# Softmax weights left undivided, with a column of ones beside the x tiles, parameter loads moved to another queue, and a new order at the end of the first half

## The diff under test

- The exponentials are no longer divided. `softmax_norm` is gone, `softmax_exp` writes no sums, and `turn_probs` waits for the exponentials.
- Each tile row in `xring` is 772 elements long instead of 768; column 768 is set to one, once. DMAs and the elementwise passes use columns 0 to 767 (`x_in`). The matmuls of half 1 take 385 columns instead of 384, so that column 384 of `feat_ps`'s half 1 becomes the sum of a sample's exponentials.
- `copy_rows` on DVE takes the reciprocal of that column (128 x 1) and multiplies while it copies; ACT's copy waits for the reciprocal and multiplies too.
- The twelve parameter DMAs are issued by POOL, after the first two tiles are scored.
- In rounds 0 to 15 ACT places the probabilities after the fifth tile instead of the seventh, DVE takes the maximum after the second tile instead of the third, and the scores are turned before the last quarter of `add_features` instead of in its middle (in round 14 still in the middle). In round 15 ACT takes the exponentials one tile sooner, and places after the fourth tile.
- At the end of the first half DVE takes the maximum ahead of the parameters. Both engines copy the rows ahead of the tiles of round 16, of which one stands before and two behind the feature groups. The turned features of a chunk-0 block use the upper two buffers of `z_ps`. Slot 0 waits for the first group only, slot 1 for the second.
- In the slots ACT places probabilities ahead of the first tile instead of behind it.
- `pick` is gone: the matmul reads `sel`'s column with a stride of zero.

```diff
-        PICK_SLOT = {unit_of(c, "c", q, 0): (c, q) for c in range(NCH) for q in range(E)}
+        GATE_SLOT = {unit_of(c, "c", q, 1): (c, q) for c in range(NCH) for q in range(E)}
-        xring = sb("xring", [P, RING_ROUNDS, CG, 2, DM])
+        xring = sb("xring", [P, RING_ROUNDS, CG, 2, DM + 4])
+        x_in = xring[:, :, :, :, 0:DM]
...
-            return (z_ps if b < CB else feat_ps)[:, g, 0:KU * P]
+            return z_ps[:, ZB - 2 + g, 0:KU * P] if b < CB else feat_ps[:, g, 0:KU * P]
...                                                        # sync
-            (the twelve parameter DMAs, after sp.wait_ge(zeroed, 1))
...                                                        # gpsimd
+            pool.wait_ge(zeroed, 1)
+            pool.wait_ge(scored, 2)
+            (the same twelve DMAs)
...                                                        # scalar
-                                                bias=neg_max[:, r % 2, h:h + 1], accum_out=expsum[:, h:h + 1])
+                                                bias=neg_max[:, r % 2, h:h + 1])
...
-                act.wait_ge(feat_added, (b + 1) * BLOCK_ROUNDS)
-                nc.scalar.activation(rows[:, 0:DM // 2], feat_ps[:, 0, 0:DM // 2], ACT.Copy).then_inc(rows_a, 1)
+                act.wait_ge(norm_ready, b + 1)
+                nc.scalar.activation(rows[:, 0:DM // 2], feat_ps[:, 0, 0:DM // 2], ACT.Copy,
+                                     scale=norm[:, :]).then_inc(rows_a, 1)
...
             for r in range(FIRST_ROUNDS):
-                sum_rows(r, range(0, 4))
+                at = 3 if r == FIRST_ROUNDS - 1 else 4
+                sum_rows(r, range(0, at))
                 if r:
                     softmax_exp(r - 1)
-                sum_rows(r, range(4, 5))
+                sum_rows(r, range(at, at + 1))
+                if r:
+                    place_probs(r - 1)
+                sum_rows(r, range(at + 1, at + 2))
                 if r == BLOCK_ROUNDS + 1:
                     copy_rows(0)
-                sum_rows(r, range(5, 7))
-                if r:
-                    place_probs(r - 1)
-                sum_rows(r, range(7, ROUND_TILES))
+                sum_rows(r, range(at + 2, ROUND_TILES))
...
             split_hi(1)
-            sum_rows(FIRST_ROUNDS, to_score(0))
             copy_rows(1)
+            sum_rows(FIRST_ROUNDS, to_score(0)[:1])
             for g in range(2):
                 features_hi(1, g)
+            sum_rows(FIRST_ROUNDS, to_score(0)[1:])
...                                                        # vector
+            nc.vector.memset(xring[:, :, :, :, DM:DM + 1], 1.0).then_inc(ones_set, 1)
...
-            def softmax_norm(r):
-                (reciprocal of expsum, then prob times it)
...
                 dve.wait_ge(feat_added, (b + 1) * BLOCK_ROUNDS)
-                nc.vector.tensor_copy(rows[:, DM // 2:DM], feat_ps[:, 1, 0:DM // 2]).then_inc(rows_b, 1)
+                if b:
+                    dve.wait_ge(rows_a, b)
+                nc.vector.reciprocal(norm[:, :], feat_ps[:, 1, DM // 2:DM // 2 + 1]).then_inc(norm_ready, 1)
+                dve.wait_ge(norm_ready, b + 1)
+                nc.vector.tensor_scalar(rows[:, DM // 2:DM], feat_ps[:, 1, 0:DM // 2], norm[:, :], None,
+                                        ALU.mult).then_inc(rows_b, 1)
...
             mask_scores(FIRST_ROUNDS - 1)
+            softmax_max(FIRST_ROUNDS - 1)
+            copy_head_params()
             set_params()
-            softmax_max(FIRST_ROUNDS - 1)
-            softmax_norm(FIRST_ROUNDS - 1)
             split_lo(0)
             split_lo(1)
-            score_tiles(FIRST_ROUNDS, to_score(0))
             copy_rows(1)
+            score_tiles(FIRST_ROUNDS, to_score(0)[:1])
             for g in range(2):
                 features_lo(1, g)
+            score_tiles(FIRST_ROUNDS, to_score(0)[1:])
...                                                        # tensor
-                            last = nc.tensor.matmul(feat_ps[32 * j:32 * j + 32, half, 0:DM // 2],
+                            last = nc.tensor.matmul(feat_ps[32 * j:32 * j + 32, half, 0:DM // 2 + half],
...
-                pe.wait_ge(pick_ready, n + 1)
-                nc.tensor.matmul(gate_bc, pick[:, :], gateT[:, :], start=True, stop=True).then_inc(gate_bc_ready, 1)
+                nc.tensor.matmul(gate_bc, sel[:, q:q + 1].to_broadcast([P, P]), gateT[:, :], start=True, stop=True).then_inc(gate_bc_ready, 1)
...
-                if s in (gate_at(c) for c in range(NCH)):
-                    pe.wait_ge(feat_ready, 2 * CB * (UNITS[s][0] + 1))
+                for c in range(NCH):
+                    if s - gate_at(c) in (0, 1):
+                        pe.wait_ge(feat_ready, 2 * CB * (c + 1) - 1 + s - gate_at(c))
```

More of the change, by code:

```diff
@@ L196, in rec_kernel @@
         head_is = sb("head_is", [P, NBLK, H])
-        sel = sb("sel", [P, E])
-        pick = sb("pick", [P, P], F32R)
+        sel = sb("sel", [P, E], F32R)
         gl = sb("gl", [P, CB, E])
@@ L349, in load_round @@
                     b, rb = divmod(r, BLOCK_ROUNDS)
-                    sp.dma_start(xring[:, r % RING_ROUNDS, j, :, :],
+                    sp.dma_start(x_in[:, r % RING_ROUNDS, j, :, :],
                                  x_v[b, rb, :, j, :, :]).then_inc(x_loaded[r % RING_ROUNDS][j], 16)
[L353 to L367, removed]
+            for r in range(ROUNDS):
                 load_round(r)
@@ L379, in _ @@
                                     base=0, pattern=[[-1, P]], channel_multiplier=1).then_inc(ident_ready, 1)
+            pool.wait_ge(zeroed, 1)
+            pool.wait_ge(scored, 2)
+            for a, at, src in ((0, 0, eb1), (0, N1, bn1_g), (0, 2 * N1, eb2), (1, 0, bn1_b), (1, N1, bn2_g),
+                               (1, N1 + N2, bn2_b), (1, N1 + 2 * N2, gb1)):
+                src = src.rearrange("e (m p) -> (e m) p", p=P)
+                pool.dma_start(prm_rows[at:at + src.shape[0], a, :], src).then_inc(prm_loaded, 16)
+            pool.dma_start(D_i.bitcast(I32), D.rearrange("(b p) -> b p", p=P)).then_inc(prm_loaded, 16)
+            pool.dma_start(gW2_rows, gW2.rearrange("h (m p) e -> (h m) (p e)", p=P)).then_inc(prm_loaded, 16)
+            pool.dma_start(hW_rows, hW.rearrange("h (m p) c -> (h m) (p c)", p=P)).then_inc(prm_loaded, 16)
+            pool.dma_start(gb2_bc[:, :, :], gb2.partition_broadcast(P)).then_inc(prm_loaded, 16)
+            pool.dma_start(hb_bc[:, :, :], hb.partition_broadcast(P)).then_inc(prm_loaded, 16)
             for u in range(SLOTS):
@@ L433, in sum_rows @@
                         act.wait_ge(mask_ready, r - 1)
-                    nc.scalar.activation(copy_out[:, t % 2, :], xring[:, r % RING_ROUNDS, j, i, :], ACT.Copy,
+                    nc.scalar.activation(copy_out[:, t % 2, :], x_in[:, r % RING_ROUNDS, j, i, :], ACT.Copy,
                                          accum_out=rowsum[:, r % 2, t:t + 1]).then_inc(summed, 1)
@@ L631, in score_tiles @@
                     nc.vector.tensor_tensor_reduce(
[L632 removed]
+                        out=prod_out[:, t % 2, :], in0=x_in[:, r % RING_ROUNDS, j, i, :], in1=aw_bc[:, :], scale=1.0,
                         scalar=0.0, op0=ALU.mult, op1=ALU.add, accum_out=score[:, r % 2, t:t + 1]).then_inc(scored, 1)
@@ L808, in _ @@
                     mask_scores(r - 1)
-                score_tiles(r, range(1, 3))
+                score_tiles(r, range(1, 2))
                 if r:
                     softmax_max(r - 1)
+                score_tiles(r, range(2, 3))
                 if r == BLOCK_ROUNDS + 2:
@@ L849, in _ @@
                     softmax_max(r - 1)
-                if third == 2 and FIRST_ROUNDS < r <= ROUNDS:
-                    softmax_norm(r - 1)
                 for c, q, half in H1_SLOT.get(s, ()):
@@ L922, in turn_probs, with add_features @@
             def turn_probs(r):
-                pe.wait_ge(prob_ready, r + 1)
+                pe.wait_ge(exp_ready, r + 1)
                 nc.tensor.transpose(soft_ps[:, P:2 * P], prob[:, :, :].rearrange("t h l -> t (h l)"),
                                     ident[:, :]).then_inc(prob_turned, 1)
-            def add_features(r, between=None):
+            def add_features(r, between=None, turn_at=(1, 0)):
                 pe.wait_ge(pwin_ready, r + 1)
@@ L936, in add_features @@
                 for i in range(2):
-                    if i and between is not None:
-                        turn_scores(between)
                     at = WIN - (4 * in_block + 2 * i)
                     for half in range(2):
+                        if between is not None and (i, half) == turn_at:
+                            turn_scores(between)
                         for j in range(CG):
-                            last = nc.tensor.matmul(feat_ps[32 * j:32 * j + 32, half, 0:DM // 2],
+                            last = nc.tensor.matmul(feat_ps[32 * j:32 * j + 32, half, 0:DM // 2 + half],
                                                     pwin[:, 2 * j + i, at:at + 32],
```

(3 more changed lines are left out.)

38 lines of the change are left out of this document (11 added, 27 removed).

## The computation

```python
mask = x.sum(-1) != 0
scores = jnp.where(mask, jnp.einsum('bld,d->bl', x, aw), -jnp.inf)
p = jax.nn.softmax(scores, axis=-1)
feature = jnp.einsum('bl,bld->bd', p, x)
g_h = relu(einsum('bd,hdk->bhk', feature, gW1) + gb1)             # 4 heads, 384 wide
g_all = softmax(einsum('bhk,hke->bhe', g_h, gW2) + gb2)
gate = g_all[arange(b), D]                                        # 8 experts
h1 = relu((einsum('bd,edk->ebk', feature, eW1) + eb1) * inv1 + bn1_b)   # 768 wide
h2 = relu((einsum('ebk,eko->ebo', h1, eW2) + eb2) * inv2 + bn2_b)       # 384 wide
rep = einsum('be,ebo->bo', gate, h2)
out = softmax((einsum('bo,hoc->bhc', rep, hW) + hb)[arange(b), D])
```

## Baseline

| | |
|---|---|
| median of 3 runs | 595.87 us (595.14 to 596.85) |
| profiled execution | 595.4 us, its span 593.6 us |
| PE busy | 514.3 us, 87% |
| PEld | 416.1 us, 70% |
| DVE | 482.8 us, 81% |
| ACT | 454.4 us, 77% |
| POOL | 81.2 us, 14% |
| DMA | 168.05 MB, mean 283 GB/s |
| chain that ended last | PE 56%, DVE 22%, DMA 11%, issue 7%, ACT 2% |

### One profiled run, no edit

The page is one execution under the profiler, slowest core; times in us unless marked ns, Lnnn a source line. Parts: engine busy times, 40 slices in busy tenths (PEclk is TensorE's granted clock), DMA queues, the critical chain, the costliest instruction groups (busy, mean ns, idle before and its releaser), DMA issues.

```text
span 593.6 us, 11283 instructions
## 1 busy us (share of the span) xinstructions
PE 514.3 (87%) x4191; PEld 416.1 (70%) x4191; DVE 482.8 (81%) x961; ACT 454.4 (77%) x1007; POOL 81.2 (14%) x118
## 2 busy tenths in 40 slices
PE   0456576666899999999999999899999999999995
PEld 0111121211878888878888888789999999999995
DVE  6989999998799898888999999765376767566753
ACT  5989999997699989888899899564555655565651
POOL 0000000001022030211212121111222222222200
PEclk9976777867799999999999999999999999999998
DMA  8999999999999999999889973545555665666520
GB/s 314 400 367 402 400 401 402 385 367 362 402 396 397 381 394 390 381 382 354 311 311 341 362 277 121 161 137 180 168 160 163 192 182 179 181 184 195 164 77 0
DMA packets 52339, 168.05 MB, mean 283 GB/s; under 512 B 4797, under 2 KB 5041, under 8 KB 52285
## 3 DMA queue, kind: packets, MB, share of 16 engines
q1 hardware_dynamic: 36012, 100.88, 44.6%
q0 software_dynamic: 16128, 66.07, 33.9%
q10 hardware_dynamic: 144, 0.39, 0.2%
HBM read 167.32 MB, written 0.00 MB: 282 GB/s over the span
## 4 chain that ended last, share of the span: by engine, by line
PE 56%; DVE 22%; DMA 11%; issue 7%; ACT 2%; SPq 1%; ACTq 0%; DVEq 0%
PE z_ps L880 15%; PE z_ps L881 15%; PE z_ps L882 15%; DVE prod_out L631 14%; DMA xring<-in_r_x_dram 11%; PE feat_ps L942 5%; DVE wlo L619 4%; PE z_ps L911 4%; ACT copy_out L434 1%; DVE h_hi L687 1%; DVE h L707 1%; PE turn_ps L975 0%; SPq L360 0%; DVE score L631 0%; ACT whi L419 0%
## 5 line engine op out<-in xcount | busy, mean ns | idle before, releaser
L631 DVE CUSTOM_DVE_ANT_0 prod_out<-xring,aw_bc 128x768 bf16<-128x768 f32 x256 | 233.3, 946 | 6.9 <-DMA xring<-in_r_x_dram 6.3
L434 ACT ACTIVATE copy_out<-xring 128x768 bf16<-128x768 f32 x256 | 212.6, 832 | 9.9 <-DMA xring<-in_r_x_dram 8.9
L880 PE MATMUL z_ps<-feat_hi,whi 128*128 128x256 f32 x720 | 207.5, 288 | 2.5 <-DVE feat_lo L666 1.2
L881 PE MATMUL z_ps<-feat_lo,whi 128*128 128x256 f32 x720 | 204.6, 284 | 0.0
L882 PE MATMUL z_ps<-feat_hi,wlo 128*128 128x256 f32 x720 | 204.5, 284 | 0.0
L619 DVE TENSOR_TENSOR wlo<-wraw,whi 128x1152 fp32r<-128x1152 f32 x106 | 143.4, 1353 | 69.8 <-ACT whi L419 69.2
L419 ACT ACTIVATE whi<-wraw 128x1152 fp32r<-128x1152 f32 x106 | 122.8, 1159 | 56.5 <-PE z_ps L882 56.4
L880 PEld LDWEIGHTS z_ps<-feat_hi,whi 128*128 128x128 f32 x720 | 139.2, 193 | 4.0 <-DVE feat_lo L666 1.6
L881 PEld LDWEIGHTS z_ps<-feat_lo,whi 128*128 128x128 f32 x720 | 139.0, 193 | 0.0
L882 PEld LDWEIGHTS z_ps<-feat_hi,wlo 128*128 128x128 f32 x720 | 138.9, 193 | 0.0
L942 PE MATMUL feat_ps<-xring,pwin 128*32 128x384 f32 x1024 | 114.6, 586 | 19.2 <-ACT pwin L452 19.2
(11 more groups left out here) (102 smaller groups left out, 333.8 us busy)
## 6 DMA issues: line engine op xcount, KB each, us to landing
xring<-in_r_x_dram SPq DMA_DIRECT2D x128, 768.0 KB, 8.1
wraw<-in_L_rec_eW_dram POOLq DMA_DIRECT2D x90, 576.0 KB, 4.5
wraw<-in_L_rec_gW_dram POOLq DMA_DIRECT2D x16, 576.0 KB, 4.5
w2raw<-in_L_rec_eW_dram POOLq DMA_DIRECT2D x6, 576.0 KB, 7.4
aw_bc<-in_L_rec_aw_dram ACTq DMA_DIRECT2D x1, 384.0 KB, 5.5
w2raw<-in_L_rec_gW_dram SPq DMA_DIRECT2D x1, 48.0 KB
h<-in_L_rec_eb_dram SPq DMA_DIRECT2D x1, 24.0 KB
h<-in_L_rec_bn_g_dram SPq DMA_DIRECT2D x1, 24.0 KB
```

The source lines that it names most:

```text
L434: nc.scalar.activation(copy_out[:, t % 2, :], xring[:, r % RING_ROUNDS, j, i, :], ACT.Copy, accum_out=rowsum[:, r % 2, t:t + 1]).then_inc( ...
L631: nc.vector.tensor_tensor_reduce(out=prod_out[:, t % 2, :], in0=xring[:, r % RING_ROUNDS, j, i, :], in1=aw_bc[:, :], scale=1.0, scalar=0.0 ...
L880: nc.tensor.matmul(psum_tile, w_hi, a_hi, start=first, stop=False)
L881: nc.tensor.matmul(psum_tile, w_hi, a_lo, start=False, stop=False)
```

## Measured

Faster: a run takes 1.4% less time than it did.

The changed kernel takes 587.21 us in the median (586.29 to 587.95, 4 runs), the kernel before 595.5 beside it: a ratio of 0.9858, with a 95% interval of 0.9834 to 0.9883. The forecast was 586.7, range 583.5 to 592. The profiled execution has a span of 585.5 us, 8.1 less than before.

What follows compares the result with a forecast made beforehand. It took the x stream, the hand-over, PE, DVE and PE again as bounds in turn; 6.3 (hand-over) + 0.3 (ACT) + 2.5 (DVE stage) = 9.1 us off 595.4 gave 586.3, as a median 586.7, range 583.5 to 592.

Steps and rivals of the forecast that it cites:

- The stages and their bounds: Whole kernel: x stream to 135 us, hand-over to 175, PE to 274, DVE to 372.5, then PE to the end.
- The x stream, 1.8 us: First half: parameter loads moved from SP to POOL close the gap in x loads, gaining 1.8 us (bounds 0 to 3.5).
- rival A: Parameter loads: the small loads cost the x stream the same on POOL, 1.8 us lost, 588.5 us; chance 0.12.
- DVE's 1.5 us: First half: without the division's 0.40 us a round DVE no longer falls behind its data, and its 1.5 us delay goes.
- in each round: First half, a sign of being wrong: a new DVE wait for `turn_scores` in each round, up to 0.4 us a round.
- The hand-over: Round 15's masked scores at 135.0 us to dense work at 145.4; dense work starts 6.3 us sooner than before.
- What came back: First dense matmul to round 16: 0.3 us more gained, for ACT's two rounds of shorter exponentials.
- rival B: Hand-over and first unit: PE at full clock, up to 1.0 us less in features, 2 in the unit, 584; chance 0.10.
- just covered: Round 16's x tiles: dense work moves 6.3 us, the data 2, and the slack of 4.1 covers the difference.
- PE's stage, 0: From 175 to 274 us: nothing gained, since PE waits for nothing; the extra column costs under 0.01 us a round.
- The DVE stage, 2.5: From 274 us: 2.8 us by the division and 0.4 by pick copies, less what PE keeps and 0.2 for a reciprocal.
- Rival C, the row length: x DMAs to about 230 us: 3088-byte rows slow the stream by 0 to 6%, up to 598.8 us; chance 0.10.

Runs made afterwards that it cites:

- e2: The changed kernel with the twelve parameter loads issued by SP again: 587.79 us, ratio 0.9862 to the kernel before.
- e5: The kernel before with undivided exponentials, column of ones and no pick copies, but old orders, loads on SP and old hand-over: 591.76 us, ratio 0.9936.
- e1: The changed kernel with block 0's rows copied ahead of placing probabilities in round 9, and round 8's scores turned after the first feature quarter: 586.88 us, ratio 0.9849.
- e7: The changed kernel with e1's repair, one x load of round 16 ahead of the weights' wait and two tiles summed before the row copy: 585.16 us, 0.9825.
- e4: The changed kernel with the division put back beside the second normalisation, probabilities placed after the sixth tile: 598.06 us, ratio 1.0038 to the kernel before.
- e6: The kernel before with only rows of 772 elements and the gate matmul reading sel's column without pick copies: 594.94 us, ratio 0.9990.
- e8: The kernel before with only the new order behind round 15 at the hand-over, division and pick copies kept: 593.2 us, ratio 0.9959.
- e9: The changed kernel with round 16's early load and tiles as in e7, but without e1's repair: 586.16 us, ratio 0.9841 to the kernel before.
- e3: The changed kernel with the old order at the end of the first half: 590.72 us, ratio 0.9914 to the kernel before.
- e10: As e7, but with two of round 16's x loads ahead of the wait for the weights: 586.29 us, ratio 0.9834 to the kernel before.

## Looking back

### Why the prediction was right, and where it was not

- **The stages and their bounds.** Right. A DVE saving counts in the first half, at the hand-over and in the DVE stage, and the last 217 us did not move.
- **The x stream, 1.8 us.** Wrong. The small transfers cost the x stream 1.2 us on POOL's queue as well (seven issues from 9.42 to 24.31 us, 14.9 us at a pace of 1.95), against 2.7 in SP's (five issues from 28.79 to 41.24). Of the difference 0.5 of landing remained at the end of round 15, and e2 shows no worth of it. This is rival A.
- **DVE's 1.5 us.** Wrong, and it is the step that failed: DVE "no longer falls behind". The division's 0.40 a round did go (e5 has its masked scores 1.0 sooner), but the prediction looked for the new wait in the ordinary round only. It stands where block 0 ends: there `turn_features(0)` is in PE's queue ahead of round 8's features and round 9's scores, and waits for a row copy that stands later in ACT's order. e1 took it away and DVE came back to its data. Among its signs of being wrong the prediction had such a wait "in each round"; it came in two rounds only, and two were enough.
- **The hand-over.** Its own length was right (10.1 against 10.4). It began 3.3 us later than forecast (138.27 against 135.0), so dense work came 3.4 sooner than in the kernel before instead of 6.3.
- **What came back.** Between the first dense matmul and round 16 the changed kernel gained 1.0 more, where I had 0.3: the first unit ran at the full clock, 1.8 us less, and 0.7 of that went into a longer wait for ACT's gate tile (1.9 instead of 1.2). That is rival B's mechanism, and what it had against it (ACT ends last) showed as well. e1 and e7 point to ACT as this stage's bound, with x tiles next; that most of a first half as early as forecast would have been given back there is argued from e1's one trace, not shown. I had written "just covered".
- **PE's stage, 0.** 0.5 us short: 95.67 and 95.59, 95.68, 95.68 with the division, 95.15 to 95.19 without, in all runs. PE is counted busy all the time in both (98.93 and 99.00 of 99.00 us from 175 us on); that the division on its way costs PE 0.5 us is shown, how is not.
- **The DVE stage, 2.5.** 3.2, and 3.1 of it by the division (e4, e5, e6, e8). The sum was 7 x 0.40 = 2.8 and 0.4 for the pick copies, less what PE would keep; the copies are worth at most 0.1, and PE kept less than feared. Why the division gives 3.1 and not 2.8 is open.
- **Rival C, the row length.** After the parameter loads no x load of the first half takes more than 8.5 us to land (8.7 in the kernel before, from 41 us on), most take 7.7 or 7.8 in both, and e6 measures no change. The Trainium skill's rule (DMA: Bandwidth & Descriptors, "How a descriptor splits into AXI transactions") does not show as 4% on the SBUF side of loads with row starts of 3088 bytes. The prediction had the DMA line at 8 or 9 "up to about 320 us"; it is so up to 341, which changes nothing in the sum.

The sum came out within 0.5 us by luck in part: misses of 3.3 us one way and 2.2 the other partly cancelled. In spans the forecast was 6.6 + 0 + 2.5 = 9.1 and the traces have 4.4 + 0.5 + 3.2 = 8.1: up to the features of round 16 it was 2.2 too many (3.3 at the masked scores, less 0.3 in the hand-over's length and 0.7 behind its end, rounded), and in the two stages behind 0.5 + 0.7 too few. The medians, 595.5 and 587.21, differ by 8.3.

### What to carry to other kernels

When a wait is moved in a loop, walk through the iterations that differ from the ordinary one: here a block's end puts transposes and a row copy into the same queues, and one wait of 1.93 us there cost what the removed division saves in five rounds (5 x 0.39). Behind an earlier start, ask which engine has its work piled up next, and fill that engine's idle time ahead of the start (two tiles summed while it waited, with one x load sooner for them, gave 1.0 to 1.4 us by the ratios). And a small transfer that is moved to another queue still costs the stream beside it: 1.2 us here, where the gap in the old queue had cost 2.7.

### What was not expected of the hardware

- Twelve small loads (196 KB in all) delay a full x stream by 1.2 us from another queue: x loads took 8.3 to 9.0 us instead of 7.8.
- A matmul whose stationary operand is one column read with a stride of zero costs no more than one with a 128 x 128 tile. The sixteen of the kernel after, and those of the kernel before (duration in ns, min/median/max):

```profile
L958 PEld LDWEIGHTS turn_ps<-gateT,sel x16: 190/192/192, 208.2 to 576.4; 128*128 128x128 f32 x16
L958 PE MATMUL turn_ps<-gateT,sel x16: 278/278/476, 208.2 to 576.5; 128*128 128x256 f32 x16
...
L966 PEld LDWEIGHTS turn_ps<-gateT,pick x16: 187/192/192, 212.7 to 584.6; 128*128 128x128 f32 x16
L966 PE MATMUL turn_ps<-gateT,pick x16: 280/281/468, 212.8 to 584.7; 128*128 128x256 f32 x16
```

- TensorE's granted clock at the start of the dense work was at one of its two levels, 0.50 (1.2 GHz) or 1.00 (2.4 GHz), and differed between runs. At the full clock the first unit's 27 matmuls took 3.3 us (the kernel after, e1, e9); in the nine other runs a part of them ran at the half clock and they took 4.5 to 5.5 us. In four of the nine (before, e3, e5, e6) PE had stood for 3.0 to 5.0 us between the features and the transposes. In the other five (e2, e4, e7, e8, e10) it had stood there for 0.8 to 1.7 us only, and e8's stop of 0.77 was shorter than the 1.04 of the kernel after. So the last stop does not decide it. What does is open, and with one trace a kernel it isn't known whether a kernel has the same clock there in every execution.
